# Cross attention: sums and denominators ordered by DMA, the row maximum turned by VectorE and sent through DRAM, the projection one tile a step

## The diff under test

- The values carry 16 columns of ones a head in place of one, so the sums of a group come with 16 equal denominators beside 16 sums. After ScalarE's copy, eight DMAs move the rows of four heads to `num_c` and `den_c`, with the 16 heads of a chunk along partitions. TensorE's two turns and ScalarE's copies after them are gone.
- VectorE takes the reciprocal of `den_c` as 128x512 twice a chunk, and GpSimd multiplies (the last half is multiplied by VectorE).
- The negated maximum is put into a tile of 32 columns, turned by VectorE within 32x32 blocks, written to DRAM and read back into the row under the queries by four DMAs.
- The projection takes one tile of 128 tokens a step, four steps in place of two, and the gate's jobs move to other steps. `x2T` has a tile of its own. The places in `LAST` and of the scatters are earlier.

```diff
+            def move_num(G):
+                c, g = divmod(G, GROUPS)
+                k, first = divmod(g * GROUP * C_DH, P)
+                sp.wait_ge(num_copied, G + 1)
+                if c >= 1:
+                    sp.wait_ge(attn_ready, DK * (c - 1) + k + 1)
+                for h in range(GROUP):
+                    to = slice(first + C_DH * h, first + C_DH * (h + 1))
+                    sp.dma_start(num_c[to, k, :], numT[VW * h:VW * h + C_DH, :]).then_inc(num_moved, 16)
+                    sp.dma_start(den_c[to, k, :], numT[VW * h + C_DH:VW * (h + 1), :]).then_inc(num_moved, 16)
...
             def stack_max(G):
-                sp.wait_ge(ring_read, 1 if G == 0 else extra_slot("max", G) + 1)
+                sp.wait_ge(neg_ready, G + 1)
+                if G >= 2:
+                    sp.wait_ge(max_stacked, 16 * GROUP * (G - 1))
+                sp.dma_start(max_d[G % 2], negT[:, G % 2, :]).then_inc(max_written, 16)
+                sp.wait_ge(max_written, 16 * (G + 1))
                 for side in range(SIDES):
                     row = HALF * side + SROWS
...
+                    for p in range(PAIRS):
+                        sp.dma_start(
+                            qstack[row:row + 1, buffer(G), p, :].bitcast(F32).rearrange("o (t a q) -> o t a q", t=TPC, q=VW),
+                            max_d[G % 2].rearrange("(a u t s p) q -> u s p t a q", a=P // VW, t=TPC, s=SIDES,
+                                                   p=PAIRS)[0:1, side, p]).then_inc(max_stacked, 16)
...
+            move_num(CHUNKS * GROUPS - 1)
             for i in range(-X_AHEAD, len(WORK) + BEHIND):
...
+            def divide(c, k):
+                pool.wait_ge(den_ready, DK * c + k + 1)
...
+                pool.tensor_tensor(attnT[:, k, :], num_c[:, k, :], den_c[:, k, :], ALU.mult).then_inc(attn_ready, 1)
...
+            def invert(c, k):
+                dve.wait_ge(num_moved, 16 * 2 * GROUP * (GROUPS * c + GROUPS // DK * (k + 1)))
+                dve.reciprocal(den_c[:, k, :], den_c[:, k, :]).then_inc(den_ready, 1)
+
+            def divide_last():
+                k = DK - 1
+                invert(CHUNKS - 1, k)
+                dve.wait_ge(den_ready, DK * CHUNKS)
+                dve.tensor_tensor(attnT[:, k, :], num_c[:, k, :], den_c[:, k, :], ALU.mult).then_inc(last_attn_ready, 1)
...
-                if kt == 3 and G >= 1:
-                    divide(G - 1)
...
+                if kt == 3 and G >= 1 and G % 2 == 0:
+                    invert((G - 1) // GROUPS, (G - 1) % GROUPS // 2)
...
             for i in range(-AHEAD, len(WORK) + BEHIND):
...
+                if i == -AHEAD:
+                    divide_last()
```

More of the change, by code:

```diff
@@ L48 @@
 LEAD = KT + 4
-TURN_MAX_AT = 10
+STACK_MAX_AT = 9
+MOVE_NUM_AT = 3
 EXPERTS, HID, TOPK = 16, 128, 4
@@ L106, in decoder_layer @@
                    for b in range(BATCHES)]
+        max_d = nc.dram_tensor("max_d", (2, P, VW), F32).ap()
         owner_d = nc.dram_tensor("owner_d", (BATCHES, P), I32).ap()
@@ L134, in decoder_layer @@
         mpart = sb("mpart", [P, 2, TPC, SIDES, PAIRS, PIECES])
-        negmax = sb("negmax", [P, TPC, GROUP])
-        maxT = sb("maxT", [GROUP, 2, CHUNK], F32R)
+        negmax = sb("negmax", [P, 2, VW])
+        negT = sb("negT", [P, 2, VW])
         rows = sb("rows", [P, 4, DIM])
@@ L218, in decoder_layer @@
         in_attention.close()
-        proj = sb("proj", [P, 2, CHUNK])
-        numN = sb("numN", [P, CHUNK])
+        proj = sb("proj", [P, TPC, DIM])
+        num_c = sb("num_c", [P, DK, CHUNK])
+        den_c = sb("den_c", [P, DK, CHUNK])
+        x2T = sb("x2T", [P, DK, CHUNK])
         w_shared = sb("w_shared", [P, W_PARTS, DIM])
@@ L288, in decoder_layer @@
         EXTRA = {}
-        for group in range(CHUNKS * GROUPS - 1):
-            EXTRA[KT * group + TURN_MAX_AT] = ("max", group + 1)
-            EXTRA[KT * (group + 1) + 2] = ("num", group)
         for c in range(CHUNKS - 1):
             first = CHUNK_STEPS * (c + 1)
-            jobs = [(4, "attnT", 0), (5, "attnT", 1), (6, "proj", 0), (7, "proj", 1), (KT - 2, "x2T", 0),
-                    (KT - 1, "x2T", 1), (KT, "logits", 0)]
+            jobs = [(4 + t, "proj", t) for t in range(TPC)] + [(11, "x2T", 0), (12, "x2T", 1), (13, "logits", 0)]
             if c == CHUNKS - 2:
-                jobs.append((KT + 6, "rank", 0))
+                jobs.append((20, "rank", 0))
             for at, what, which_one in jobs:
@@ L300, in decoder_layer @@
                 EXTRA[first + at] = (what, (c, which_one))
-        STEP_SLOT = [1]
+        STEP_SLOT = [0]
         for step in range(STEPS):
@@ L326, in unit_bank @@
             return (4, 6)[u % 2]
-        LAST = {0: ("num", 0), 4: ("attnT", 0), 5: ("attnT", 1), 8: ("proj", 0), 9: ("proj", 1), 17: ("x2T", 0),
-                18: ("x2T", 1), 21: ("logits", 0), 31: ("rank", 0)}
+        LAST = {3: ("proj", 0), 5: ("proj", 1), 7: ("proj", 2), 9: ("proj", 3), 13: ("x2T", 0), 14: ("x2T", 1),
+                17: ("logits", 0), 27: ("rank", 0)}
         IN_TURN = []
@@ L349, in decoder_layer @@
         COMBINE_AT = {77 + (8 * t) // 3: t for t in range(GATE_FIRST)}
-        SCATTER_AT = {(39 + 3 * k if k < 10 else 58 + k): divmod(k, TPC) for k in range(TOPK * TPC)}
+        SCATTER_AT = {(35 + 7 * k // 2 if k < 10 else 58 + k): divmod(k, TPC) for k in range(TOPK * TPC)}
         CLEARS = [(b, at, min(X_SLOTS, SLOT_TILES[b] - at)) for b in range(BATCHES)
@@ L478, in _ @@
                     stack_queries(G + 3)
-                if kt == TURN_MAX_AT and G + 1 < CHUNKS * GROUPS:
+                if kt == MOVE_NUM_AT and G >= 1:
+                    move_num(G - 1)
+                if kt == STACK_MAX_AT and G + 1 < CHUNKS * GROUPS:
                     stack_max(G + 1)
@@ L486, in _ @@
                     load_shared()
-                if s == CHUNK_STEPS * (CHUNKS - 1) + KT + 11:
+                if s == CHUNK_STEPS * (CHUNKS - 1) + KT + 12:
                     place_owner(0)
@@ L497, in _ @@
                     load_tile(i + X_AHEAD)
-                if i == 38:
+                if i == 34:
                     place_owner(1)
@@ L552, in _ @@
             pool.wait_ge(ctx_ready, 1)
-            link(pool.memset(region1[:, KW:KW + VALS], 0.0))
-            pool.memset(region1[:, KW:KW + VALS].rearrange("p (h w) -> p h w", w=VW)[:, :, C_DH:C_DH + 1], 1.0).then_inc(zeros_ready, 1)
+            link(pool.memset(negmax[:, :, :], 0.0))
+            pool.memset(region1[:, KW:KW + VALS], 1.0).then_inc(zeros_ready, 1)
             pool.wait_ge(zeros_ready, 2)
@@ L603, in _ @@
                       base=TOKEN_TILES[0] * P * TOPK, channel_multiplier=1).then_inc(cleared_rows, 2)
+            def divide(c, k):
+                pool.wait_ge(den_ready, DK * c + k + 1)
+                if c >= 1 and k == 0:
+                    pool.wait_ge(ring_full, extra_slot("proj", (c - 1, TPC - 1)) + 1)
+                pool.tensor_tensor(attnT[:, k, :], num_c[:, k, :], den_c[:, k, :], ALU.mult).then_inc(attn_ready, 1)
             for c in range(CHUNKS - 1):
+                for part in range(DK):
+                    divide(c, part)
                 inverse_deviation(c_var, c_rstd, c, TPC)
@@ L614, in _ @@
                     scatter(t, j)
+                if j == 1:
+                    divide(CHUNKS - 1, 0)
             for i in range(-AHEAD, len(WORK) + BEHIND):
-                if i == 13:
+                if i == 10:
                     inverse_deviation(c_var, c_rstd, CHUNKS - 1, TPC)
@@ L697, in _ @@
                                        bias=bq_c[:, f:f + 1]).then_inc(qf_copied, 1)
[L700 to L704, removed]
             def copy_num(G):
@@ L708, in copy_num, with copy_proj, copy_x2T @@
                 if G >= 1:
-                    act.wait_ge(ring_full, extra_slot("num", G - 1) + 1)
+                    act.wait_ge(num_moved, 16 * 2 * GROUP * G)
                 act.activation(numT[:, :], bank(NUM_BANK), ACT.Copy).then_inc(num_copied, 1)
-            def copy_numN(G, n):
+            def copy_proj(c, t, n):
                 act.wait_ge(ring_full, n + 1)
[L714 to L718, removed]
+                if c >= 1:
+                    act.wait_ge(co_read, TPC * (c - 1) + t + 1)
+                act.activation(proj[:, t, :], ring(n)[:, 0:DIM], ACT.Copy).then_inc(ring_read, 1)
+            def copy_x2T(c, k, n):
                 act.wait_ge(ring_full, n + 1)
@@ L721, in copy_attnT @@
                     act.wait_ge(ring_full, extra_slot("logits", (c - 1, 0)) + 1)
[L722 to L732, removed]
+                act.activation(x2T[:, k, :], ring(n), ACT.Copy).then_inc(ring_read, 1)
             def copy_logits(c, n):
@@ L747, in exp_gate @@
                                ACT.Exp).then_inc(gate_exp, 1)
-            def last_attnT(k):
-                act.wait_ge(attnT_ready, k + 1)
-                act.activation(attnT[:, k, :], turn_bank("attnT", k), ACT.Copy).then_inc(attnT_copied, 1)
             def last_x2T(k):
```

(183 more changed lines are left out.)

39 lines of the change are left out of this document (9 added, 30 removed).

## The program it belongs to

```python
Q = (query @ Wq + bq).reshape(b, sq, NUM_HEADS, HEAD_DIM).transpose(0, 2, 1, 3)
K = (key @ Wk + bk).reshape(...)      # 1601 keys
V = (value @ Wv + bv).reshape(...)
scores = jnp.einsum('bhqd,bhkd->bhqk', Q, K) * scale
attn = jax.nn.softmax(scores, axis=-1)
out = jnp.einsum('bhqk,bhkd->bhqd', attn, V)
out = out.transpose(0, 2, 1, 3).reshape(b, sq, EMBED_DIM)
return out @ Wo + bo
```

## Baseline

| | |
|---|---|
| measured, median of 3 | 1206.52 us (1202.01 to 1215.67) |
| the profiled execution's own time | 1193.18 us, span 1191.4 us |
| PE busy | 1064.3 us (89%) |
| DVE busy | 764.1 us (64%) |
| ACT busy | 660.7 us (55%) |
| POOL busy | 231.9 us (19%) |
| L1425, the maximum of one unit of scores, DVE | x384, mean 1224 ns |
| 320 to 460 us, in the attention: PE, DVE, ACT busy; granted clock | 135.87, 123.60, 115.44 of 140 us; 1.00 |
| 740 to 840 us, in the attention | 94.89, 71.50, 59.56 of 100 us; 0.76 |
| 900 to 930 us, the end of the attention; DMA share | 29.22, 0.00, 17.37 of 30 us; 0.50; 0.77 |
| 930 to 960 us, the first tiles of the experts | 26.63, 10.17, 12.59 of 30 us; 0.92 |

### Profiler output for the unedited kernel

How to read it: one execution, slowest core, us unless ns; L and a number is a source line. 1 busy time by engine, 2 the same in 40 slices (tenths; PEclk the granted TensorE clock), 3 DMA queues, 4 the chain that set the end, 5 groups by cost and what they waited for, 6 DMA issues and landing times.

```text
span 1191.4 us, 19687 instructions
## 1 busy us (share of the span) xinstructions
PE 1064.3 (89%) x7244; PEld 562.7 (47%) x7244; DVE 764.1 (64%) x1207; ACT 660.7 (55%) x1418; POOL 231.9 (19%) x271
## 2 busy tenths in 40 slices
PE   6996798779999999999999999998999999878981
PEld 2473465433444444344443444433322578666760
DVE  1315786795888987889888898866600245223874
ACT  1211232105888876788866888754655556544561
POOL 1305011500000000000000000002552045555464
PEclk9998899855999997899997999957765899989996
DMA  8001963200322012002210000002229035442683
GB/s 315 1 1 59 149 69 111 84 1 1 81 68 63 17 58 68 10 20 68 68 46 1 15 15 15 1 2 24 74 92 285 7 96 150 129 129 101 221 255 128
DMA packets 64290, 92.28 MB, mean 77 GB/s; under 512 B 8386, under 2 KB 49348, under 8 KB 63940
## 3 DMA queue, kind: packets, MB, share of 16 engines
q1 hardware_dynamic: 52740, 66.67, 20.7%
q0 software_dynamic: 7584, 20.79, 5.3%
q10 hardware_dynamic: 3872, 3.56, 0.9%
HBM read 48.09 MB, written 42.76 MB: 76 GB/s over the span
## 4 chain that ended last, share of the span: by engine, by line
PE 74%; DVE 13%; issue 6%; ACT 2%; ACTq 2%; DMA 1%; another core or an unknown queue 1%; POOL 1%; SPq 0%; POOLq 0%; DVEq 0%
PE psum L1030 22%; PE psum L989 15%; PE psum L1016 11%; PE psum L1208 7%; DVE mpart L1425 4%; PE psum L1226 3%; PE psum L875 2%; PE psum L1169 2%; ACTq L649 1%; PE psum L892 1%; PE psum L863 1%; PE psum L959 1%; PE psum L1059 1%; PE psum L1040 1%; DVE region L1339 1%
## 5 line engine op out<-in xcount | busy, mean ns | idle before, releaser
L810 ACT ACTIVATE region<-psum 128x512 f32<-128x512 f32 (+1 forms) x832 | 451.2, 595 | 179.8 <-PE psum L1016 154.8
L1425 DVE TENSOR_REDUCE mpart<-psum 128x2 f32<-128x1024 f32 x384 | 461.6, 1224 | 94.8 <-PE psum L989 88.4
L1030 PE MATMUL psum<-region 128*32 128x256 f32 (+1 forms) x3328 | 304.4, 443 | 6.4 <-ACT numT L710 6.3
L989 PE MATMUL psum<-kstack,qstack 48*128 48x512 f32 (+1 forms) x1024 | 237.4, 492 | 17.9 <-DVE mpart L1425 16.8
L1016 PE MATMUL psum<-qstack,kstack 49*128 49x512 f32 (+1 forms) x832 | 201.8, 463 | 9.9 <-issue 8.0
L989 PEld LDWEIGHTS psum<-kstack,qstack 48*128 48x128 f32 x1024 | 98.3, 205 | 212.4 <-issue 109.6
L1030 PEld LDWEIGHTS psum<-region 128*32 128x32 f32 (+1 forms) x3328 | 70.2, 115 | 145.6 <-issue 103.9
L563 POOL TENSOR_TENSOR rstd<-var_eps,half_neg 128x1 f32<-128x1 f32 (+1 forms) x20 | 14.4, 719 | 624.2 <-DVE var_eps L1475 530.3
L1016 PEld LDWEIGHTS psum<-qstack,kstack 49*128 49x128 f32 (+1 forms) x832 | 115.3, 207 | 41.8 <-ACT region L810 24.1
L1599 DVE SCALAR_TENSOR_TENSOR silu_h<-tanh_h,psum 128x128 f32<-128x128 f32 x110 | 31.6, 287 | 150.5 <-ACT tanh_h L779 122.3
L583 POOL DMA_INDIRECT given_d<-y_out,x_in x94 | 93.4, 994 | 111.7 <-ACT y_out L793 86.5
(11 more groups left out here) (182 smaller groups left out, 984.0 us busy)
## 6 DMA issues: line engine op xcount, KB each, us to landing
x_in<-sorted_d SPq DMA_DIRECT2D x94, 129.0 KB
sorted_d<-x_in SPq DMA_DIRECT2D x7, 1548.0 KB, 7.2
given<-given_d SPq DMA_DIRECT2D x16, 512.0 KB
qstack<-qparts_d SPq DMA_DIRECT2D x96, 64.0 KB, 2.3
kstack<-kparts_d SPq DMA_DIRECT2D x6, 800.5 KB, 26.7
qparts_d<-region SPq DMA_DIRECT2D x4, 1024.0 KB, 4.1
kparts_d<-region SPq DMA_DIRECT2D x2, 1601.0 KB, 7.2
xT<-in_xT SPq DMA_DIRECT2D x1, 2048.0 KB, 9.0
```

Of the source, the lines that this page charges most:

```text
L810: act.activation(prob[0:rows_of, s % 3, j, :], ring(n)[0:rows_of], ACT.Exp).then_inc(ring_read, 1)
L989: mm = pe.matmul(bank(unit_bank(u) + side)[:, at * w:(at + 1) * w], qstack[rows_of, buffer(G), p, t * P:(t + 1) * P], kstack[rows_of, g * ...
L1030: mm = pe.matmul(bank(NUM_BANK)[VW * j:VW * (j + 1), q], vals[0:r, g, kt, j, :], prob[0:r, s % 3, j, q], start=(kt == 0 and half == 0), st ...
L1425: dve.tensor_reduce(mpart[:, G % 2, qt, :, p, n], both, X, ALU.max).then_inc(max_read, 1)
```

## Measured

The edit cost 2.5% of the run time.

The change makes the kernel slower: 1242.08 us (median of 10; 1232.78 to 1272.27) against 1212.84 us (median of 10; 1200.11 to 1235.98), ratio 1.0253 with a 95% interval of 1.0195 to 1.0312. Executions of one and the same kernel differ here by some per cent with TensorE's granted clock; the ratios are formed without the executions that lie more than 1.5% above the fastest of their kernel, the medians from all of them. The profiled execution after took 1238.68 us with a span of 1235.9 us and a mean granted clock of 0.85, where the one before had 1191.4 us and 0.884.

What follows compares the result with a forecast made beforehand. The prediction took TensorE, issuing nearly without a gap in the attention, as the bound, with VectorE close behind. Its terms, -30 (turns) + 12 (lumps) + 3 (end) = -15 us, gave 1192 us, range 1172 to 1214.

Steps and rivals of the forecast that it cites:

- small divisions: On VectorE in the attention: 15 small divisions of 0.245 + 0.425 us go away, 10 us less.
- VectorE's lumps: Attention: seven reciprocals, 20 us, each in one piece, with TensorE standing for most of each; 12 us net charged.
- The turns that leave TensorE: Attention: 36 turns removed from TensorE at 0.69 us, 25 us at the full clock, taken as 30 us for lower-clock stretches.
- The stall at the start of the experts: After the attention: VectorE waits about 8 us for the last eight moves and a reciprocal before the experts' first activation.
- The way of the maximum through DRAM: Attention: about 9 us between the maximum's reduction and the group's first scores, so it should fit.
- the end: Start of the experts: about 8 us of waiting against some 5 us of waits and turns that go, +3 us.
- strongest way to the slower side: VectorE is the true bound, TensorE's gain turns into waits, other items add 10 us: 1217 us; slower by over 1% 0.16.
- late moves: In that slower case: moves late behind bulk transfers, with the reciprocals and the stalled first experts, add 10 us together.

## Looking back

### Why the prediction was wrong

The prediction forecast 1192 us, a gain; the kernel became 2.5% slower.

**The main cause.** VectorE takes seven reciprocals of 128x512 within the attention, each 3.35 us in one piece. TensorE is only two units of scores ahead of VectorE, so in three of the seven groups of 13 steps that hold a reciprocal it stands still for 2.75 to 4.26 us until VectorE reads scores again, and in three others for 3.49 to 5.29 us until the reciprocal and the product behind it let the projection start. In or behind the stop its granted clock falls from 1.00 to 0.50, where a half step (one unit of scores) takes 2.16 us in place of 1.23. With the reciprocals cut down to 16 columns, which leaves out part of the division, and all else of the change kept, the kernel took 1191.69 us against 1208.90 us of the kernel before, ratio 0.982; the whole change has 1.0253. With nothing but the seven reciprocals added to the kernel before it took 1255.74 us against 1208.90 us, ratio 1.0357.

**The step that failed.** The prediction priced the reciprocals by their VectorE time: about 2.9 us each, 20 us. Against them it set the 10 us of small divisions that go, and it charged "12 us net to VectorE's lumps", so 22 us for the reciprocals. The reciprocal was nearly right in itself (3.35 us measured), and so was the step that TensorE stands for most of each. But the term measured about 52 us: 0.0433 of 1209 us between the two ratios above, 7.5 us for each. It was mis-sized since the price was the stop alone. In one group that could be parted, the stop cost 2.73 us and the half clock behind it 5.07 us: the group took 34.11 us with 16 columns, 36.84 us with the whole reciprocal but TensorE kept busy by 16 matmuls in the gap, and 41.91 us as the change has it. For whole executions an estimate can be made from the span and the mean granted clock of each: the span times what the clock lacks of 1 is the time lost to the lower clock. On average over the executions that the ratios are formed from, it is 192 us after (span 1234.5 us, clock 0.845) and 154 us with 16 columns (1184.9 us, 0.870), so 38 of the 50 us between these spans. For the kernel before with the reciprocals alone added it is 191 us (1250.0 us, 0.847) against 158 us without them (1206.9 us, 0.869), 34 of 43 us. That leaves about 10 to 12 us for the stops, no more than was charged; time that TensorE stood idle at the lower clock counts on the clock's side here. The lower clock stood in the prediction only as a reason why a removed turn is worth more, never as something that the change itself could bring about.

**What was right.** The turns that leave TensorE were priced at 0.69 us each at the full clock, two to a group. Groups at the full clock went from 34.58 to 33.18 us, 1.40 us less.

Page "VectorE: DVE Perf Modes" of the Trainium skill (section "First, the fixed hardware budget") says that a reciprocal runs as a repeated divide in the pipe. It gives no time, and no run here shows the repeats; what the trace shows is 3.35 us for a reciprocal of 128x512, where the product of the same size took 0.69 us on VectorE.

The stall at the start of the experts was forecast at about 8 us, and TensorE stands still for 8.13 us there, from the last moves, a reciprocal and the product ahead of the first activation. The way of the maximum through DRAM fitted: no wait of TensorE for it is among those of the attention. The sum without the lumps nearly holds: -30 us for the turns and +3 us for the end, net of what goes there, make -27 us, and the kernel with 16 columns measured -22 us (0.018 of 1209), with an interval of -11 to -33. Two things in this sum were off. The small divisions that go, 10 us in the prediction's account, do not show as a further gain; with them the sum would be about -35 us, outside that interval. And the end cost more than its 3 us: the span behind the attention grew from 256.0 to 267.0 us in the two profiled executions.

**The rivals.** The prediction's strongest way to the slower side was that VectorE's total time is the bound, so that TensorE's gain turns into waits, and that the reciprocals, late moves and stalled first experts add 10 us. The bound is not what happened: with each reciprocal cut into 8 pieces, one a step, and the projection 7 steps later, VectorE spends 29.9 us on them in place of 23.5, and the kernel took 1203.58 us against 1208.90 us of the kernel before. The late moves did little: VectorE waits 7.2 us for them in six times between 320 and 780 us, and the kernel with 16 columns keeps them and gains. The stall at the experts is real, 8.13 us, but that kernel keeps it too.

**What stays open.** The half clock also comes without a gap. In the kernel before, the clock falls at 464 us, although TensorE was busy for at least 1.7 of every 2 us in the 12 us ahead of it, and in two of six groups whose gap was filled with matmuls it fell all the same. So it is shown that the reciprocals in one piece bring the lower clock with them, and in four groups that it stays away when TensorE is kept busy; what else brings it down is not shown. The clock's share of the whole loss is the estimate above, not a measurement.

### What to carry to other kernels

Where one engine runs a few units ahead of another, price a new instruction on the second by its length in one piece against that lead, not by its share of the total; what doesn't fit in the lead is a stop of the first engine. If the first is TensorE, count the lower clock behind the stop too: in the group that could be parted it cost nearly twice the stop, and over whole executions about three times, by the estimate above. Cutting the same work into one small piece a step removes most of it: in that group it cost 0.41 us in place of 7.80, at the full clock in both the cut and the 16-column kernel.

### What the runs showed of the hardware that was not expected

A reciprocal on VectorE takes 6.3 ns a column beyond its start: 0.538 us for 64 columns and 3.353 us for 512. A stop of TensorE of 4.26 us was followed by 10 us at half clock in one group after, one of 3.74 us by 20 us, and one of 2.75 us, after 2 us of work at the full clock, by about 51 us, with TensorE busy all that time.
